# A DLRM tower on one core: the copies that build the a stack move from SyncE's queue to ScalarE's

## The chip, the cores and the metric

The kernel runs on one core of one Trainium2 chip. TensorE (PE) multiplies matrices, VectorE (DVE) and ScalarE (ACT) work on elements, GpSimd (POOL) gathers rows, SyncE (SP) issues transfers, and 16 DMA engines move the bytes. The metric is the device time of one execution in microseconds.

## The reference

A batch of 1024 samples looks up 39 embeddings of 16 floats each, in 39 tables. Two layers of a compressed interaction network follow, and a tower of three dense layers:

```python
z  = einsum('bmd,bnd->bdmn', X0, X0)      # 39 x 39 products for each sample and dim
X1 = z.reshape(b, d, 39*39) @ W0          # 128 outputs
z  = einsum('bmd,bnd->bdmn', X0, X1)      # 39 x 128 products
X2 = z.reshape(b, d, 39*128) @ W1         # 128 outputs
h  = concat([sum_d X1, sum_d X2, dense_ctx])       # 272
y  = relu(relu(h @ W_top1 + b_top1) @ W_top2 + b_top2) @ W_top3
```

All of it is in float32. Rows of small tables (18 of them in tile 0, 9 in the later tiles) are found by a matmul with a one-hot matrix (hot_sb), the others by indirect gathers.

## The kernel before, in words

The batch is cut into 8 tiles t of 128 samples, and each tile into 4 chunks q of 32 samples by 16 dims, which are 512 columns. Chunks are counted through as c = 4t + q, so 32 in all. For each tile the embeddings are turned to s_sb: fields on partitions (the 39 fields repeated three times and a bit), samples and dims along the free axis. Two tiles are held.

The 39 x 39 products of a chunk are made as 7 products of shifted stacks (s = 0 to 6, STEPS = 7). a_sb holds three copies of 39 fields, turned by 13, 0 and 26 rows; b_sb holds for each shift from 1 to 6 the 117 rows of s_sb that begin at this shift. [...] For each chunk these are 3 copies of 78 KB for a and 6 copies of 234 KB for b. Both buffers hold two chunks, so chunk c may be copied when the products of chunk c-2 are done: this is the wait on z_ready. At the first chunk of a tile there is also a wait on s_ready, for all four parts of s_sb.

What each engine does for chunk (t, q), each in the order written:

- SP (SyncE): the three a copies, the six b copies (those of shifts 1 and 2 count on one semaphore, the "early group", those of 3 to 6 on another, the "later group"); at q = 2 also the hot ids of a later tile.
- DVE: `product(t, q, s)` for s = 0 to 6, z_sb = b * a, into a ring of 7 slots, so it can run 7 products ahead of PE. At q = 2 it also does three selects of table rows (row_sb, row_hot_sb, block_sb, rows_sb), after products 3, 4 and 5.
- PE: `weigh(c, s)` sums the seven products into acc; after weigh(c, 0) it does `pair_sums(c-1)` (out in wide) and `turn_x`, which begin the second layer. In between stand the picks of small table rows for the next tile (q = 1), `turn_s` of the next tile (q = 2), and the matmuls of the last layers for the tiles before.
- ACT: `keep_x1g(c-1)` copies acc to x1g_sb, which pair_sums(c-1) waits for; `keep_g(c-1)` copies the result of pair_sums. Then, by q: at 0 `far` (distances for the one-hot matrix) and, from tile 2, `keep_h1` and `keep_h2`; at 1 `keep_y`; at 2 four `keep_s`, which write s_sb of the next tile; at 3 `keep_z2`.

pair_sums(c) waits for x1g_ready, and at q = 1 also for block_masked, that is until VectorE has read the picked rows out of the same banks:

```python
pe.wait_ge(x1g_ready, c + 1)
pe.wait_ge(xd_ready, c + 1)
wait(pe, g_ready, PARTS * c)
if q == 1 and t + 1 < TILES:
    pe.wait_ge(block_masked, banks_before(t + 2))
```

Here q is that of the chunk c that is summed; so the wait on block_masked stands in the chunk after, q = 2.

Of the kernel before, what the change touches and what calls it, by code (L numbers as in the profile page):

```python
# [33 lines left out]
FIELDS, DIM, BATCH, OUT = 39, 16, 1024, 128  # L34
TILE = 128
TILES = BATCH // TILE
CHUNKS = 4
COLS = TILE * DIM // CHUNKS
TURNS = (13, 0, 26)
# [46 lines left out]
def build(nc, ctx_t, ids, small_ids, hot_ids, tables, w0_mn, w0_nm, w1, wt1, wt1_rest, wt2, bt2, wt3,  # L86
# [10 lines left out]
    with ExitStack() as ctx:  # L97
# [134 lines left out]
        @block.sync  # L232
        def _(sp):
            sp.dma_start(ids_sb[:, :, :], ids.rearrange("(t p) f -> p t f", p=TILE)).then_inc(ids_in, 16)
            sp.dma_start(small_ids_sb[:, :], small_ids.to_broadcast([128, small * TILE])
                         ).then_inc(small_ids_in, 16)
            sp.dma_start(consts_sb[:, :], consts).then_inc(consts_in, 16)
            for f in range(small):
                sp.dma_start(small_table(f)[:, 0:BLOCK * DIM], tables[f].rearrange("(p h) d -> p (h d)", h=BLOCK)
                             ).then_inc(small_in, 16)  # L240
            sp.dma_start(wt1_ctx[:, :], wt1_rest).then_inc(ctx_in, 16)
            sp.dma_start(ctx_sb[:, :], ctx_t).then_inc(ctx_in, 16)
            sp.dma_start(ident_sb[:, :], ident).then_inc(ident_in, 16)
            for weights, dst in ((w0_mn, w0_sb), (w0_nm, w0_other)):
                short = weights.shape[0] - (STEPS - 1) * STACK
                sp.dma_start(dst[0:short, 0, :], weights[0:short, :]).then_inc(w0_in, 16)
                sp.dma_start(dst[:, 1:, :],
                             weights[short:, :].rearrange("(t p) o -> p t o", p=STACK)).then_inc(w0_in, 16)
            sp.dma_start(w1_sb[:, :, :], w1.rearrange("(m n) o -> n m o", n=OUT)).then_inc(top_in, 16)
            sp.dma_start(wt1_sb[:, :, :], wt1.rearrange("(c p) h -> p c h", p=128)).then_inc(top_in, 16)  # L250
            sp.dma_start(wt2_sb[:, :, :], wt2.rearrange("(c p) h -> p c h", p=128)).then_inc(top_in, 16)
            sp.dma_start(wt3_sb[:, :], wt3).then_inc(top_in, 16)
            sp.dma_start(bt2_sb[:, :], bt2).then_inc(bias_in, 16)

            def next_hot_ids(t):

                wait(sp, far_ready, t)
                sp.dma_start(hot_ids_sb[:, :], hot_ids[t - 1:t, :].to_broadcast([128, HOT * TILE])
                             ).then_inc(hot_ids_in, 16)

            def chunk(t, q):

                c = CHUNKS * t + q
                if q == 0:
                    sp.wait_ge(s_ready, 4 * (t + 1))
                wait(sp, z_ready, STEPS * (c - 1))
                columns = slice(PART * q, PART * (q + 1))
                for j, turned in enumerate(TURNS):
                    sp.dma_start(a_sb[j * FIELDS:(j + 1) * FIELDS, q % 2, :],  # L269
                                 s_sb[turned:turned + FIELDS, t % 2, columns, :].rearrange("r b d -> r (b d)")  # L270
                                 ).then_inc(a_in[q % 2], 16)
                for k in range(1, STEPS):
                    sp.dma_start(b_sb[:, q % 2, k - 1, :],  # L273
                                 s_sb[SHIFTS[k]:SHIFTS[k] + STACK, t % 2, columns, :].rearrange("r b d -> r (b d)")
                                 ).then_inc(b_in[q % 2][k >= B_GROUPS[1]], 16)

            next_hot_ids(1)
            for t, q in every_chunk:
                chunk(t, q)
                if q == 2 and t + 2 < TILES:  # L280
                    next_hot_ids(t + 2)
            sp.wait_ge(top_ready, 5 * TILES + 1)
            sp.dma_start(out, y_sb[:, :, :].rearrange("p j b -> p (j b)")).then_inc(stored, 16)
            sp.wait_ge(stored, 16)
# [151 lines left out]
        def _(act):  # L436
# [70 lines left out]
            def keep_y(t):  # L507
                act.wait_ge(top_done, 4 * t + 4)
                nc.scalar.copy(y_sb[:, t, :], top_ps[0:1, 0:TILE]).then_inc(top_ready, 1)  # L509

            def chunk(t, q):
                c = CHUNKS * t + q
                if c:
                    keep_x1g(c - 1)
                    keep_g(c - 1)
                if q == 0:
                    if t + 1 < TILES:
                        far(t + 1)
                    if t >= 2:
                        keep_h1(t - 2)  # L520
                        keep_h2(t - 2)
                if q == 1 and t >= 2:
                    keep_y(t - 2)
                if q == 2 and t + 1 < TILES:
                    for n in range(4):
                        keep_s(t + 1, n)
                if q == 3 and t >= 1:
                    keep_z2(t - 1)

            for n in (0, 2):  # L530
                keep_s(0, n)
            keep_context(CTX_EARLY, CTX_PARTS)
            for t, q in every_chunk:
                chunk(t, q)
# [254 lines left out]
```

## Time and profile before

| what | value |
|---|---|
| median of 3 runs | 473.02 us (472.47 to 473.86) |
| the profiled execution's own time | 476.71 us |
| its span, first to last instruction | 474.9 us |
| mean granted TensorE clock | 0.946 |
| PE busy | 425.2 us (90%) |
| DVE busy | 233.0 us (49%) |
| ACT busy | 141.1 us (30%) |
| POOL busy | 236.0 us (50%) |

Busy times are shares of the span. Instructions that issue transfers are not counted as busy, so SP has no row here; its queue is read from its own timeline. A granted clock of 1.0 is 2.4 GHz, 0.5 is 1.2 GHz.

### The profile page before, as it was taken

Reading aid. Unit: us, or ns where it says so; the run is one execution under the profiler, and the core shown is the slowest. Engines: PE = TensorE matmul, PEld = TensorE weight load, DVE = VectorE, ACT = ScalarE, POOL = GpSimd, SP = SyncE. Lnnn points to the kernel's source line nnn. Section 1 sums busy time; section 2 is a strip of 40 time slices with the busy share of each in tenths; the row PEclk is TensorE's granted clock in tenths of the full one; section 3 lists DMA queues with packets and bytes.
Section 4 is the critical chain, followed back from the end, with each engine's and each line's share of the span. In section 5 each row is a group of like instructions: output and inputs, shape, how many; then the busy total and the mean of one; then the engine's idle time right before and its main releaser. Section 6 shows DMA issues by size and latency. Waiting matters only on the chain.

```text
span 474.9 us, 9963 instructions
## 1 busy us (share of the span) xinstructions
PE 425.2 (90%) x4162; PEld 403.6 (85%) x4162; DVE 233.0 (49%) x403; ACT 141.1 (30%) x256; POOL 236.0 (50%) x235
## 2 busy tenths in 40 slices
PE   0476894999599999999999999999999999999786
PEld 0434894998599999999999999999999999999785
DVE  0372548354834566355736583459345844453000
ACT  2022022432222423233334324332424132432201
POOL 5777777777777777777477726773000000000000
PEclk9985596899789999999999999999999999999989
DMA  6594775267516750676056714672264317440000
GB/s 171 141 281 137 221 230 137 58 202 222 166 26 219 227 173 8 202 216 207 18 161 213 217 51 124 209 221 89 81 223 143 125 50 234 151 137 1 1 0 2
DMA packets 46032, 67.60 MB, mean 142 GB/s; under 512 B 9284, under 2 KB 17216, under 8 KB 45859
## 3 DMA queue, kind: packets, MB, share of 16 engines
q1 hardware_dynamic: 38595, 65.05, 42.9%
q0 software_dynamic: 7392, 1.91, 4.2%
q8 instruction: 33, 0.54, 0.5%
q14 instruction: 12, 0.10, 0.1%
HBM read 13.25 MB, written 0.00 MB: 28 GB/s over the span
## 4 chain that ended last, share of the span: by engine, by line
PE 66%; DVE 8%; DMA 7%; issue 6%; SPq 5%; POOL 4%; ACT 2%; DVEq 0%
PE acc L570 32%; PE top_ps L611 13%; PE wide L599 7%; DMA b_sb<-s_sb 5%; POOL rows_sb L293 4%; PE top_ps L633 4%; PE wide L551 3%; SPq L273 3%; DVE z_sb L380 3%; SPq L269 3%; DVE block_sb L333 3%; PE xg_ps L581 2%; PE top_ps L623 1%; PE top_ps L624 1%; DMA rows_sb<-in_tbl,ids_sb 1%
## 5 line engine op out<-in xcount | busy, mean ns | idle before, releaser
L293 POOL DMA_INDIRECT rows_sb<-in_tbl,ids_sb x231 | 235.8, 1021 | 90.3 <-issue 70.4
L570 PE MATMUL acc<-w_sb,z_sb 117*128 117x128 f32 (+1 forms) x1792 | 240.6, 284 | 2.6 <-DVE z_sb L380 2.6
L570 PEld LDWEIGHTS acc<-w_sb,z_sb 117*128 117x128 f32 (+1 forms) x1792 | 222.4, 198 | 7.5 <-ACT ctx_h L457 2.6
L380 DVE TENSOR_TENSOR z_sb<-b_sb,a_sb 117x512 f32<-117x512 f32 x192 | 131.5, 692 | 151.1 <-PE acc L570 98.5
L489 ACT COPY g_sb<-wide 128x320 f32<-128x320 f32 x128 | 76.7, 752 | 78.4 <-PE wide L599 78.4
L611 PE MATMUL top_ps<-g_sb,w_sb 128*128 128x128 f32 x624 | 82.4, 277 | 0.3 <-ACT y_sb L509 0.3
L611 PEld LDWEIGHTS top_ps<-g_sb,w_sb 128*128 128x128 f32 x624 | 76.5, 194 | 0.6 <-ACT y_sb L509 0.6
L480 ACT COPY x1g_sb<-acc 128x512 f32<-128x512 f32 x32 | 18.8, 587 | 106.8 <-PE acc L570 106.8
L599 PE MATMUL wide<-xd_sb,x1g_sb 32*128 32x80 f32 x1024 | 38.0, 287 | 11.9 <-DVE block_sb L333 11.7
L599 PEld LDWEIGHTS wide<-xd_sb,x1g_sb 32*128 32x128 f32 x1024 | 33.3, 194 | 16.1 <-issue 13.0
L380 DVE TENSOR_TENSOR z_sb<-s_sb,a_sb 78x512 f32<-78x512 f32 x32 | 21.9, 686 | 24.8 <-DMA a_sb<-s_sb 15.1
L339 DVE TENSOR_REDUCE rows_sb<-block_sb 128x48 f32<-128x480 f32 x27 | 26.1, 965 | 0.9
L473 ACT COPY s_sb<-wide 124x512 f32<-124x512 f32 x30 | 16.2, 588 | 30.2 <-PE wide L551 30.1
L633 PE MATMUL top_ps<-h_sb,wt_sb 128*128 128x128 f32 x128 | 19.0, 298 | 5.9 <-ACT h_sb L499 5.9
L633 PEld LDWEIGHTS top_ps<-h_sb,wt_sb 128*128 128x128 f32 x128 | 16.9, 208 | 7.3 <-ACT h_sb L499 7.3
L551 PE MATMUL wide<-ident_sb,rows_sb 128*124 128x128 f32 x128 | 18.5, 294 | 4.6 <-DVE rows_sb L360 4.6
L551 PEld LDWEIGHTS wide<-ident_sb,rows_sb 128*124 128x124 f32 x128 | 17.1, 191 | 5.9 <-issue 5.9
L668 PE MATMUL wide<-hot_tables,hot_sb 125*128 125x161 f32 (+1 forms) x126 | 20.9, 301 | 1.1 <-DVE hot_sb L313 1.1
L668 PE MATMUL wide<-hot_tables,early_hot 125*128 125x161 f32 (+1 forms) x18 | 5.2, 482 | 18.5 <-DMA rest_tables<-in_tbl 18.5
L668 PEld LDWEIGHTS wide<-hot_tables,early_hot 125*128 125x128 f32 (+1 forms) x18 | 4.8, 333 | 18.5 <-issue 18.5
L397 DVE TENSOR_TENSOR h_sum<-top_ps,ctx_h 128x512 f32<-128x512 f32 x8 | 5.5, 686 | 30.1 <-PE top_ps L624 30.1
L668 PEld LDWEIGHTS wide<-hot_tables,hot_sb 125*128 125x128 f32 (+1 forms) x126 | 17.9, 190 | 1.3 <-DVE hot_sb L313 1.3
(48 smaller groups left out, 189.5 us busy)
## 6 DMA issues: line engine op xcount, KB each, us to landing
b_sb<-s_sb SPq DMA_DIRECT2D x192, 234.0 KB
a_sb<-s_sb SPq DMA_DIRECT2D x96, 78.0 KB
hot_ids_sb<-in_hot_ids SPq DMA_DIRECT2D x7, 576.0 KB
rows_sb<-in_tbl,ids_sb POOLq DMA_INDIRECT x231
small_ids_sb<-in_small_ids SPq DMA_DIRECT2D x1, 1152.0 KB, 7.3
wt_sb<-in_wt SPq DMA_DIRECT2D x2, 512.0 KB, 9.8
rest_tables<-in_tbl SPq DMA_DIRECT2D x6, 78.1 KB
hot_tables<-in_tbl SPq DMA_DIRECT2D x5, 78.1 KB
```

The lines of the kernel that those rows point to most:

```text
L293: nc.gpsimd.indirect_dma_start(rows_sb[:, u, f * DIM:(f + 1) * DIM], None, tables[f], bass.IndirectOffsetOnAxis(ap=ids_sb[:, t, f:f + 1], ...
L339: nc.vector.tensor_reduce(rows_sb[:, t % 2, fields.start * DIM:fields.stop * DIM].rearrange("p (f d) -> p f d", d=DIM), block_sb[:, :, :, ...
L380: nc.vector.tensor_tensor(z_sb[0:rows, slot, :], shifted, a_sb[0:rows, q % 2, :], ALU.mult).then_inc(z_ready, 1)
L473: nc.scalar.copy(s_sb[:, t % 2, :, DS * n:DS * (n + 1)], wide[n][0:HEIGHT, :].rearrange("r (d b) -> r b d", d=DS)).then_inc(s_ready, 1)
L480: nc.scalar.copy(x1g_sb[:, c % 2, :, :], acc[c % 2][:, :].rearrange("p (g n) -> p g n", g=GROUPS)).then_inc(x1g_ready, 1)
L489: nc.scalar.copy(samples[:, r], wide[r][:, 0:GROUPS * PAIR * EXT].rearrange("n (g j m) -> n g j m", g=GROUPS, j=PAIR)).then_inc(g_ready, 1)
L551: last = nc.tensor.transpose(wide[n][0:HEIGHT, k * TILE:(k + 1) * TILE], rows[:, DS * n + k, :], ident_sb[:, :])
L570: last = nc.tensor.matmul(acc[c % 2][:, g * OUT:(g + 1) * OUT], z_sb[0:rows, slot, g * 128:(g + 1) * 128], w0_sb[0:rows, s, :], start=(s = ...
L599: last = nc.tensor.matmul(wide[r][:, g * PAIR * EXT:(g + 1) * PAIR * EXT], x1g_sb[part, c % 2, g, :], xd_sb[part, c % 2, g, :, :].rearrang ...
L611: last = nc.tensor.matmul(top_ps[:, 0:TILE], w1_sb[:, m, :], g_sb[:, t % 2, m, :], start=(m == 0), stop=(m == FIELDS - 1))
L633: last = nc.tensor.matmul(top_ps[:, k * TILE:(k + 1) * TILE], wt2_sb[:, n, k * 128:(k + 1) * 128], h1_sb[:, n, :], start=(n == 0), stop=(n ...
L668: last = nc.tensor.matmul(bank[:, j * WIDTH:(j + 1) * WIDTH], hot[0:lines[f], f * TILE:(f + 1) * TILE], small_table(f), start=True, stop=True)
```

## The change

The three a copies of a chunk leave SP's program. ScalarE issues them in a new function, `next_a`, with the same addresses, sizes and semaphores. It issues those of chunks 0 and 1 ahead of its loop, and those of chunk c + 2 at the end of its work for chunk c. The wait for free buffers is the same, on z_ready; the wait on s_ready stands ahead of every set.

```diff
@@ SP, chunk(t, q) @@
                 wait(sp, z_ready, STEPS * (c - 1))
                 columns = slice(PART * q, PART * (q + 1))
-                for j, turned in enumerate(TURNS):
-                    sp.dma_start(a_sb[j * FIELDS:(j + 1) * FIELDS, q % 2, :],
-                                 s_sb[turned:turned + FIELDS, t % 2, columns, :].rearrange("r b d -> r (b d)")
-                                 ).then_inc(a_in[q % 2], 16)
                 for k in range(1, STEPS):
@@ ACT @@
+            def next_a(c):
+
+                t, q = divmod(c, CHUNKS)
+                act.wait_ge(s_ready, 4 * (t + 1))
+                wait(act, z_ready, STEPS * (c - 1))
+                for j, turned in enumerate(TURNS):
+                    act.dma_start(a_sb[j * FIELDS:(j + 1) * FIELDS, q % 2, :],
+                                  s_sb[turned:turned + FIELDS, t % 2, PART * q:PART * (q + 1), :].rearrange("r b d -> r (b d)")
+                                  ).then_inc(a_in[q % 2], 16)
+
@@ ACT, chunk(t, q) @@
                 if q == 3 and t >= 1:
                     keep_z2(t - 1)
+                if c + 2 < CHUNKS * TILES:
+                    next_a(c + 2)

             for n in (0, 2):
                 keep_s(0, n)
+            next_a(0)
+            next_a(1)
             keep_context(CTX_EARLY, CTX_PARTS)
```

On SP, at the first three chunks of the program, the queue before reads (a "DMA" is an issue; the wait in brackets is what the issue waits for):

```order
L269 DMA a_sb<-s_sb 39x512 [waits s_ready]
L269 DMA a_sb<-s_sb 39x512 x2
L273 DMA b_sb<-s_sb 117x512 x6
L269 DMA a_sb<-s_sb 39x512 x3
L273 DMA b_sb<-s_sb 117x512 x6
L269 DMA a_sb<-s_sb 39x512 [waits z_ready]
L269 DMA a_sb<-s_sb 39x512 x2
L273 DMA b_sb<-s_sb 117x512 x6
```

The same place in the changed kernel, where chunks 0 and 1 follow each other without a wait:

```order
L258 DMA hot_ids_sb<-in_hot_ids 128x1152 [waits far_ready]
L269 DMA b_sb<-s_sb 117x512 [waits s_ready]
L269 DMA b_sb<-s_sb 117x512 x11
L269 DMA b_sb<-s_sb 117x512 [waits z_ready]
L269 DMA b_sb<-s_sb 117x512 x5
```

Twenty-seven issues became eighteen, and b's of chunk 0 stand first.

On ACT, before, from the first chunk of tile 2 (q = 0) to the second; the h_sb rows are keep_h1 and keep_h2, hot_sb is far, x1g_sb is keep_x1g:

```order
L480 COPY x1g_sb<-acc 128x512 [waits g_done,w0_done]
L489 COPY g_sb<-wide 128x4x2x40 [waits g_done]
L489 COPY g_sb<-wide 128x4x2x40 x3
L445 ACTIVATE hot_sb<-hot_ids_sb,consts_sb 128x1152 [waits blocks_picked,hot_ids_in]
L499 ACTIVATE h_sb<-h_sum 128x512 [waits h1_added]
L504 ACTIVATE h_sb<-top_ps,bt_sb 128x128 [waits top_done]
L504 ACTIVATE h_sb<-top_ps,bt_sb 128x128
L480 COPY x1g_sb<-acc 128x512 [waits g_done,w0_done]
```

The same place on ACT in the changed kernel, with the piece at q = 1 behind it:

```order
L495 ACTIVATE h_sb<-h_sum 128x512 [waits h1_added]
L500 ACTIVATE h_sb<-top_ps,bt_sb 128x128 [waits top_done]
L500 ACTIVATE h_sb<-top_ps,bt_sb 128x128
L513 DMA a_sb<-s_sb 39x512 [waits z_ready,s_ready]
L513 DMA a_sb<-s_sb 39x512 x2
L476 COPY x1g_sb<-acc 128x512 [waits g_done,w0_done]
L485 COPY g_sb<-wide 128x4x2x40 [waits g_done]
L485 COPY g_sb<-wide 128x4x2x40 x3
L505 COPY y_sb<-top_ps 1x128 [waits top_done]
L513 DMA a_sb<-s_sb 39x512 [waits z_ready,s_ready]
L513 DMA a_sb<-s_sb 39x512 x2
L476 COPY x1g_sb<-acc 128x512 [waits g_done,w0_done]
```

Three issues now stand between the chunk's own work and the next chunk's copy of acc.

## Rows read from the trace of the kernel before

**Rows 1.** The page's slices: granted TensorE clock, 40 slices of 11.9 us.

```profile
PEclk9985596899789999999999999999999999999989
```

**Rows 2.** The page's chain that ended last: share of the span by engine.

```profile
PE 66%; DVE 8%; DMA 7%; issue 6%; SPq 5%; POOL 4%; ACT 2%; DVEq 0%
```

**Rows 3.** Busy us by engine (count), clock, DMA share, GB/s, in steady state.

```profile
178.00:228.00 50.00, 49.58 (x523) 47.96 (x522) 28.64 (x51) 16.73 (x30) 38.41 (x39) 1.00 0.51 154
```

**Rows 4.** Waits: engine, line, waited for: us in total, times, longest.

```profile
PE wide L599 <- DVE block_sb L333: 11.7, 5, 6.0
...
PE top_ps L633 <- ACT h_sb L499: 5.9, 8, 2.9
...
PE wide L668 <- DVE hot_sb L313: 1.1, 1, 1.1
```

**Rows 5.** PE's timeline in the ramp: start us, us, what [idle before]; L599 is pair_sums.

```profile
77.81 2.01 PE L599 MATMUL wide<-xd_sb,x1g_sb 32*128 32x80 f32 x32 [5.99 <-DVE block_sb L333]
...
91.30 1.13 PE L599 MATMUL wide<-xd_sb,x1g_sb 32*128 32x80 f32 x32
...
125.84 2.01 PE L599 MATMUL wide<-xd_sb,x1g_sb 32*128 32x80 f32 x32 [5.22 <-DVE block_sb L333]
```

**Rows 6.** SP's queue in the ramp: start us, us, what.

```profile
41.78 2.53 SPq L269 DMA_DIRECT2D a_sb<-s_sb  x3
44.35 4.79 SPq L273 DMA_DIRECT2D b_sb<-s_sb  x6
...
89.38 2.35 SPq L269 DMA_DIRECT2D a_sb<-s_sb  x3
...
97.05 3.12 SPq L269 DMA_DIRECT2D a_sb<-s_sb  x3
```

**Rows 7.** DVE's timeline in the ramp: products (L380) and the last select.

```profile
54.05 2.54 DVE L380 TENSOR_TENSOR z_sb<-b_sb,a_sb 117x512 f32<-117x512 f32 x4 [3.29 <-DMA b_sb<-s_sb]
...
70.84 0.69 DVE L380 TENSOR_TENSOR z_sb<-b_sb,a_sb 117x512 f32<-117x512 f32 x1 [3.67 <-DMA b_sb<-s_sb]
...
77.00 0.66 DVE L333 TENSOR_TENSOR block_sb<-wide,row_hot_sb 128x480 f32<-128x480 f32 x1
```

**Rows 8.** Windows as in rows 3: ramp, behind the second stall, tail.

```profile
46.00:70.00 24.00, 21.61 (x164) 20.73 (x165) 12.05 (x20) 4.57 (x7) 18.96 (x17) 0.73 0.72 221
50.00:52.00 2.00, 1.79 (x8) 1.79 (x9) 0.76 (x2) 0.00 (x0) 1.45 (x2) 0.50 0.78 248
72.00:76.00 4.00, 0.00 (x0) 0.00 (x0) 3.86 (x8) 0.00 (x0) 3.04 (x4) 0.99 0.86 235
...
124.00:134.00 10.00, 8.16 (x62) 7.97 (x63) 5.83 (x13) 2.37 (x4) 7.56 (x9) 0.50 0.24 61
...
451.00:454.00 3.00, 2.55 (x12) 2.55 (x13) 0.00 (x0) 0.40 (x1) 0.00 (x0) 0.56 0.00 0
```

**Rows 9.** Timelines of ACT and of PE's pair_sums in steady state.

```profile
187.50 1.07 ACT L473 COPY s_sb<-wide 124x512 f32<-124x512 f32 x2 [0.70 <-PE wide L551]
...
200.95 0.27 ACT L495 COPY z_sb<-top_ps 128x128 f32<-128x128 f32 x1 [5.06 <-PE top_ps L611]
...
213.83 0.62 ACT L504 ACTIVATE h_sb<-top_ps,bt_sb 128x128 f32<-128x128 f32 x2 [3.04 <-PE top_ps L633]
214.72 0.59 ACT L480 COPY x1g_sb<-acc 128x512 f32<-128x512 f32 x1 [0.27 <-PE acc L570]
...
192.30 1.13 PE L599 MATMUL wide<-xd_sb,x1g_sb 32*128 32x80 f32 x32
...
204.42 1.13 PE L599 MATMUL wide<-xd_sb,x1g_sb 32*128 32x80 f32 x32
...
215.50 1.13 PE L599 MATMUL wide<-xd_sb,x1g_sb 32*128 32x80 f32 x32
```

**Rows 10.** Issues by source line on SP's queue: ns min/median/max, first and last start.

```profile
L269 SPq DMA_DIRECT2D a_sb<-s_sb x96: 743/756/1882, 41.8 to 415.0; - x96
...
L258 SPq DMA_DIRECT2D hot_ids_sb<-in_hot_ids x7: 430/549/1156, 33.7 to 311.3; - x7
```

## The prediction

> **What bounds the kernel now.** The slices come first: TensorE's granted clock is at its upper level (2.4 GHz) in nearly every slice from 60 us on, but falls back twice in the first third [rows 1]. The chain of waits is two thirds TensorE, with a transfer of b_sb and SP's queue holding the next shares [rows 2]. So there are two regimes. In steady state TensorE is busy 49.6 of 50 us [rows 3], and whatever stalls it by a microsecond costs a microsecond. In the ramp (tiles 0 and 1, to about 126 us) SP, the copies and VectorE run the chain: among the waits, TensorE stands 11.7 us before pair_sums, for block_sb [rows 4]. Two of the five waits make nearly all of it, 5.99 and 5.22 us [rows 5].
>
> Both long stalls have one cause. SP issues nine copies per chunk, at about 0.8 us each: three in 2.53 us, six in 4.79 us, 7.4 us with the gap [rows 6]. VectorE's product (chunk 2, shift 3) cannot start before b's later group has landed, at 70.84 us; the three selects behind it end 6.8 us later (77.00 + 0.66), and pair_sums(1) starts at 77.81 [rows 5, 7]. Chunk 6 repeats it, with pair_sums(5) at 125.84. After each stall TensorE comes back at its lower level (1.2 GHz): in 124 to 134 us it is granted 0.50 over 8.2 busy us [rows 8]. The first stall is followed by the same [rows 1].
>
> **What the change does to the ramp.** SP loses three of nine issues, so a chunk's b copies need 4.8 us of it instead of 7.4. The a copies run beside them on ScalarE. They start no earlier by condition: both versions wait for the products of chunk c-2.
>
> The moved bytes stay: 0.234 MB of a and 1.404 MB of b per chunk, 1.638 MB. SP offered that in 7.4 us, at 222 GB/s; the 16 engines moved 221 GB/s from 46 to 70 us at a share of 0.72, and 248 in the best short window [rows 8]. With b alone at 0.8 us per 0.234 MB, SP offers 293 GB/s, so the engines become the limit. I take 235 GB/s, the rate of 72 to 76 us, when SP had just stopped and a backlog drained [rows 8]; 221 and 248 are the bounds. The fixed part I calibrate on before: from the first issue (41.78) to b(2)'s landing (70.84) are 29.1 us, in which b(0) to b(2), a(0) to a(3) and the 0.59 MB of hot ids moved, 5.74 MB, or 26.0 us at 221: 3.1 us are left. Some 1.4 us of them are the head in which only a's 0.234 MB are offered in 2.5 us, and that goes; I take 2.4, with 3.1 and 1.7 as bounds.
>
> First stall: three chunks are 4.914 MB, 20.9 us at 235. With 2.4 the landing is at 41.78 + 23.3 = 65.1; the selects end 6.8 later, 71.9, and pair_sums(1) starts near 72.1 instead of 77.81: **5.7 us**. TensorE is there in time: it stood from 71.8 before, and is earlier now. (Bounds: 3.8 at 221 and 3.1; about 7.5 at 248 and 1.7, where TensorE's own arrival limits.) The stall shrinks to some 3 us, so I let the slow clock after it stay.
>
> Second stall: the copies of tile 1 are released at T = 89.38 [rows 6]. There ScalarE now issues a(4) behind its last keep_s, 2.4 us, ahead of keep_x1g(2), so that copy (0.59 us) ends at T + 3.0, and pair_sums(2), at 91.30 or T + 1.9 before [rows 5], is late by 1.1 us. Three chunks later b(6) lands at T + 23.3, selects end T + 30.1. TensorE reached pair_sums(5) at 125.84 - 5.22 = T + 31.2; the 1.1 us just added and the 1.1 us wait for hot_sb [rows 4], also late data, cancel. So it does not stall, and starts at T + 31.2 instead of T + 36.5: **5.2 us** (4.3 at 221 and 3.1). The slow clock behind that stall goes with it: 8.2 busy us at half, **4.1 us**.
>
> Ramp: 5.7 + 5.2 + 4.1 = 15.0 us gained, bounds 12.2 and 20.9 (the latter if the first slow clock goes too).
>
> **What it does to ScalarE in steady state.** 96 issues at a median of 0.756 us [rows 10] come to it, 2.36 us per chunk with the gaps. Its average load hides them; its order does not. The issue stands at the end of ScalarE's chunk, ahead of the next keep_x1g, which frees pair_sums on TensorE. Four places:
> - q = 0, tiles 2 to 7. keep_h2 ends at 213.83 + 0.62 = 214.45; keep_x1g follows at 214.72, pair_sums at 215.50 [rows 9]. Now the issues run 214.48 to 216.84, the copy (0.59) to 217.46, pair_sums at 217.5. TensorE is in order and has nothing ahead of it: **2.0 us** of stall, six times, 12.0 us.
> - q = 1: keep_y follows the first copies of the chunk, while the next keep_x1g waits for its last weigh; hidden by ScalarE's idle time between.
> - q = 2, from tile 1: the last keep_s ends at 188.57, issues end at 190.96, the copy at 191.6, against pair_sums at 192.30 [rows 9]: hidden by 0.7 us.
> - q = 3: keep_z2 ends at 201.22, the copy now at 204.25, against 204.42 [rows 9]: just hidden. Here a(13) is issued until 203.6, and TensorE wants its product only around 214, ahead of pair_sums at 215.50: 10 us, twice what b(0) took from its last issue to its landing. Free.
>
> No row shows an issue on ScalarE. Bounds: an issue of 0.43 us, the cheapest of another copy on SP's queue [rows 10], makes the first place 1.0 us, 6.0 in all. SP's dear set, 3.12 us for three [rows 6], makes it 2.8 there and 0.6 at q = 3: 20.4. I take SP's median, the same copy with the same shapes.
>
> The start costs nothing: the last two keep_context copies wait behind six issues, so TensorE's first weigh slips 1 us, but shift 3 of chunk 0 waits for b until after 52 us anyway (54.05 before [rows 7]).
>
> **Sum.** -15.0 + 12.0 = -3.0 us. The profiled execution took 476.71 us for a span of 474.9, so 473.7 would be its successor; the median of the timed runs is 473.02, 3.7 below the profiled one, so 470.0.
>
> **A rule against it.** In 46 to 70 us the engines moved 221 GB/s and SP issued at its full pace [rows 6, 8]. The Trainium skill, "DMA: Bandwidth & Descriptors", section "Issuing engines are not separate DMA queues", says that all queues run on the same 16 engines and that issuing from several saves only the sequencer's issue time, usually small beside the transfer. By that rule the ramp would keep its pace, and the sum would be 480.2 instead of 470.0 (the first rival); here issue time is not small, 0.8 us against about 1 us per copy, and the trace cannot decide between the two.
>
> **The rivals.**
> 1. *The DMA engines hold the pace* (0.17). Landings keep their spacing, only the head start of 2.4 us counts, once in each tile; both stalls and slow clocks stay. Gain 4.8, cost 12.0: 480.2. For it: 4.9 us from b(0)'s last issue (44.35 + 4.79) to its landing (54.05) [rows 6, 7], as behind a backlog. Against: the same engines did 235 to 248.
> 2. *The 2.0 us stalls drop the clock* (0.12), the other side. At the tail TensorE's longest wait for h_sb, 2.9 us, was followed by granted 0.56 from 451 to 454 us [rows 4, 8], 1.3 us lost. Six such are 8: 478. It decides from 0.5 us lost per stall on. Against: that wait was longer.
> 3. *Issues of SP and ScalarE exclude one another* (0.10). At q = 2 both are released by the same keep_s: a's three take six slots, 4.75 us, 1.7 us of stall, six times; at q = 0 SP is released 1 us into a's issues, 1.3 us more, six times. That is 18, with most of the ramp's gain lost: about 500. The Trainium skill, "Perfetto Trace Analysis", section "DMA Instruction — HWDGE (DVE, Sync)", describes a shared descriptor generator that is locked for each instruction; no row here has two such queues at once.
> 4. *The ramp gains more* (0.18): 248 GB/s, and the first stall too short for the clock to fall: 20.9 - 12.0, 464.
>
> **Numbers.** The forecast has 0.43, and by its bounds reaches from 464 to 474. Below 0.3% (1.4 us) this measurement can hardly tell a change from none. Faster by more: 0.30 of the forecast's 0.43 and rival 4, 0.48. Same: 0.13. Slower: rivals 1 to 3, 0.39. The range 462 to 482 holds all but rival 3 and half of the tails.
>
> **What would show it.** SP's queue: six issues per chunk, about 4.8 us. b(2)'s product near 65 us, the second wait for block_sb gone, PEclk full past 100 us. ScalarE: a group of 96 issues of 0.76 us. TensorE: a new wait of 2.0 us on x1g_sb in six tiles, none at q = 2 and 3 except 1.1 us in tile 0. It is wrong if b(2) lands near 70 us, if that wait is not near 12 us in total, or if the clock falls behind it.

## The result, and the profile after

| | median us | lowest to highest | ratio to before, 95% |
|---|---|---|---|
| before | 473.44 (4 runs) | 472.47 to 474.51 | 1 |
| changed | 494.93 (4 runs) | 493.22 to 496.05 | 1.045 (1.0411 to 1.0489) |

The change costs 21.5 us, where a gain of 3 was forecast. Executions more than 1.5% above a kernel's fastest count as slow; the ratios, here and below, leave them out, the medians do not. The profiled execution of the changed kernel took 494.76 us for a span of 493.0, at a mean granted clock of 0.917 (0.946 before). Line numbers have moved: pair_sums is L609, keep_x1g L476, keep_h2 L500, next_a's issues L513, the product L376, b's copies L269.

The page's slices of granted clock and the chain, which answer to [rows 1, 2]:

```profile
PEclk9975697899999799979999899989997999989989
PE 67%; DMA 7%; SPq 5%; issue 5%; DVE 5%; POOL 4%; ACTq 3%; ACT 3%; DVEq 0%
```

Before, the clock was 9 in every slice from 13 to 38; now six of these show 7 or 8 (14, 18, 23, 27, 31 and 36), one for each of tiles 2 to 7, and issues on ScalarE ("ACTq") have come into the chain.

The waits (engine, line, waited for: total us, times, longest) show what stands at those places, against [rows 4]:

```profile
PE wide L609 <- ACT x1g_sb L476: 9.4, 7, 1.8
PE wide L609 <- DVE block_sb L329: 4.0, 2, 3.0
PE acc L580 <- ACT ctx_h L453: 4.8, 1, 4.8
DVE z_sb L376 <- DMA a_sb<-s_sb: 82.9, 21, 7.4
```

The wait for block_sb fell from 11.7 to 4.0 us. A wait of pair_sums for keep_x1g, which did not exist, is 9.4 us. VectorE's wait for a is long, 82.9 us (15.1 before), but VectorE has idle time; the first experiment tells whether it matters.

TensorE's pair_sums(1) to (6) in the ramp, and then pair_sums(11) to (13) and (16) in steady state, of which (12) and (16) are those at q = 0, against [rows 5, 9] (start, us, what, [idle before]):

```profile
75.53 2.01 PE L609 MATMUL wide<-xd_sb,x1g_sb 32*128 32x80 f32 x32 [3.00 <-DVE block_sb L329]
89.03 1.13 PE L609 MATMUL wide<-xd_sb,x1g_sb 32*128 32x80 f32 x32 [1.29 <-issue]
98.54 1.13 PE L609 MATMUL wide<-xd_sb,x1g_sb 32*128 32x80 f32 x32
106.42 1.13 PE L609 MATMUL wide<-xd_sb,x1g_sb 32*128 32x80 f32 x32
119.60 1.13 PE L609 MATMUL wide<-xd_sb,x1g_sb 32*128 32x80 f32 x32 [0.97 <-DVE block_sb L329]
134.44 1.13 PE L609 MATMUL wide<-xd_sb,x1g_sb 32*128 32x80 f32 x32
...
200.71 1.13 PE L609 MATMUL wide<-xd_sb,x1g_sb 32*128 32x80 f32 x32
213.33 1.30 PE L609 MATMUL wide<-xd_sb,x1g_sb 32*128 32x80 f32 x32 [1.47 <-ACT x1g_sb L476]
229.50 1.13 PE L609 MATMUL wide<-xd_sb,x1g_sb 32*128 32x80 f32 x32
...
267.50 1.13 PE L609 MATMUL wide<-xd_sb,x1g_sb 32*128 32x80 f32 x32 [1.47 <-ACT x1g_sb L476]
```

Before, pair_sums(5) and pair_sums(6) were at 125.84 and 142.77, so at the end of the ramp the changed kernel is 8.3 us ahead. After that it loses. At q = 0 it waits 1.47 us, and the next pair_sums comes 16.17 us later, where 13.1 is the time at full speed. A tile, from 213.33 to 267.50, takes 54.17 us; before it took 49.5.

ScalarE at the same place, against [rows 9] ("ACTq" rows are its issues):

```profile
210.12 0.37 ACT L500 ACTIVATE h_sb<-top_ps,bt_sb 128x128 f32<-128x128 f32 x1 [3.04 <-PE top_ps L643]
210.18 0.79 ACTq L513 DMA_DIRECT2D a_sb<-s_sb  x1
210.38 0.36 ACT L500 ACTIVATE h_sb<-top_ps,bt_sb 128x128 f32<-128x128 f32 x1
211.00 1.60 ACTq L513 DMA_DIRECT2D a_sb<-s_sb  x2
212.69 0.59 ACT L476 COPY x1g_sb<-acc 128x512 f32<-128x512 f32 x1 [1.95 <-PE acc L580]
```

Three issues end at 212.60, and only then keep_x1g starts. The row names acc as the releaser, but from 211.86 (213.33 - 1.47) TensorE stood still; what held the copy is the queue ahead of it. Without the issues it could have started 0.27 us behind keep_h2 [rows 9], near 211.0. It is 1.7 us late, and for 1.47 of them TensorE has nothing to do.

What follows the stall is read from windows (length, busy us of PE, PEld, DVE, ACT, POOL with counts, clock, DMA share, GB/s), with the same 50 us as [rows 3] ahead of them:

```profile
178.00:228.00 50.00, 48.27 (x462) 46.35 (x462) 24.07 (x41) 15.28 (x28) 38.97 (x37) 0.93 0.52 153
213.00:215.00 2.00, 1.67 (x36) 1.53 (x36) 0.00 (x0) 0.30 (x2) 1.70 (x2) 0.79 0.62 192
215.00:216.00 1.00, 1.00 (x6) 0.92 (x6) 0.00 (x0) 1.00 (x2) 0.70 (x2) 0.50 0.75 217
220.00:221.00 1.00, 1.00 (x5) 1.00 (x5) 0.69 (x1) 0.00 (x0) 0.69 (x2) 0.51 0.55 153
221.00:222.00 1.00, 1.00 (x10) 1.00 (x10) 0.00 (x0) 0.00 (x0) 0.70 (x1) 1.00 0.44 130
```

From about 214.6 to 221 TensorE is busy without a gap at its lower level, 1.2 GHz. These 6.4 us at half speed are the 3.1 lost (16.17 - 13.1): twice the stall that came before them.

Over all, pair_sums(6) to pair_sums(31) took 304.70 us before (142.77 to 447.47) and 331.29 after (134.44 to 465.73): 26.6 us more. Six stalls are 9.1 of them (five of 1.47, one of 1.77). The other 17.5 come behind the stalls: 16.9 are in the intervals from these six pair_sums to the next ones, with the clock low, 3.0 to 3.1 in five of them and 1.5 in one. With the ramp's 8.3 and 0.2 at the end: 26.6 - 8.3 - 0.2 = 18.1, the difference of the spans. (By medians it is 21.5; the profiled execution of before was one of its longer ones.)

### The profile page after: what moved, and what is told of

The parts are those of the page before. It is cut to its first block, busy times and chain, and to the rows that moved or that the text cites. A ratio compares the mean times of both kernels' runs of the same rounds, so it can differ in the third digit from the quotient of the medians.

```text
span 493.0 us, 9993 instructions
## 1 busy us (share of the span) xinstructions
PE 438.1 (89%) x4162; PEld 412.7 (84%) x4162; DVE 232.0 (47%) x403; ACT 141.8 (29%) x256; POOL 243.1 (49%) x235
## 4 chain that ended last, share of the span: by engine, by line
PE 67%; DMA 7%; SPq 5%; issue 5%; DVE 5%; POOL 4%; ACTq 3%; ACT 3%; DVEq 0%
PE acc L580 31%; PE top_ps L621 14%; PE wide L609 7%; SPq L269 5%; DMA b_sb<-s_sb 4%; POOL rows_sb L289 4%; PE top_ps L643 4%; PE wide L561 3%; ACTq L513 3%; PE wide L678 2%; PE xg_ps L591 2%; DVE z_sb L376 2%; PE top_ps L652 1%; PE top_ps L633 1%; DMA rows_sb<-in_tbl,ids_sb 1%
## 5 line engine op out<-in xcount | busy, mean ns | idle before, releaser
L289 POOL DMA_INDIRECT rows_sb<-in_tbl,ids_sb x231 | 242.9, 1052 | 88.7 <-issue 69.9
L580 PE MATMUL acc<-w_sb,z_sb 117*128 117x128 f32 (+1 forms) x1792 | 248.4, 290 | 4.8 <-ACT ctx_h L453 4.8
L580 PEld LDWEIGHTS acc<-w_sb,z_sb 117*128 117x128 f32 (+1 forms) x1792 | 229.9, 204 | 10.6 <-ACT ctx_h L453 6.3
L376 DVE TENSOR_TENSOR z_sb<-b_sb,a_sb 117x512 f32<-117x512 f32 x192 | 131.4, 690 | 109.4 <-PE acc L580 92.0
L376 DVE TENSOR_TENSOR z_sb<-s_sb,a_sb 78x512 f32<-78x512 f32 x32 | 22.0, 687 | 84.2 <-DMA a_sb<-s_sb 82.9
L476 ACT COPY x1g_sb<-acc 128x512 f32<-128x512 f32 x32 | 18.8, 586 | 132.5 <-PE acc L580 115.6
L609 PE MATMUL wide<-xd_sb,x1g_sb 32*128 32x80 f32 x1024 | 39.1, 293 | 15.3 <-ACT x1g_sb L476 9.4
L609 PEld LDWEIGHTS wide<-xd_sb,x1g_sb 32*128 32x128 f32 x1024 | 34.2, 199 | 20.1 <-ACT x1g_sb L476 11.0
L678 PE MATMUL wide<-hot_tables,hot_sb 125*128 125x161 f32 (+1 forms) x126 | 22.1, 313 | 0.0
L678 PEld LDWEIGHTS wide<-hot_tables,hot_sb 125*128 125x128 f32 (+1 forms) x126 | 19.5, 204 | 0.0
```

The costliest lines, as they stand in the source:

```text
L289: nc.gpsimd.indirect_dma_start(rows_sb[:, u, f * DIM:(f + 1) * DIM], None, tables[f], bass.IndirectOffsetOnAxis(ap=ids_sb[:, t, f:f + 1], ...
L376: nc.vector.tensor_tensor(z_sb[0:rows, slot, :], shifted, a_sb[0:rows, q % 2, :], ALU.mult).then_inc(z_ready, 1)
L476: nc.scalar.copy(x1g_sb[:, c % 2, :, :], acc[c % 2][:, :].rearrange("p (g n) -> p g n", g=GROUPS)).then_inc(x1g_ready, 1)
L580: last = nc.tensor.matmul(acc[c % 2][:, g * OUT:(g + 1) * OUT], z_sb[0:rows, slot, g * 128:(g + 1) * 128], w0_sb[0:rows, s, :], start=(s = ...
L609: last = nc.tensor.matmul(wide[r][:, g * PAIR * EXT:(g + 1) * PAIR * EXT], x1g_sb[part, c % 2, g, :], xd_sb[part, c % 2, g, :, :].rearrang ...
L678: last = nc.tensor.matmul(bank[:, j * WIDTH:(j + 1) * WIDTH], hot[0:lines[f], f * TILE:(f + 1) * TILE], small_table(f), start=True, stop=True)
```

## Experiments

The theory (A): what costs is the order on ScalarE. Three issues stand ahead of keep_x1g at q = 0, TensorE stalls, and the stall brings its clock down. The rival (B): two engines' transfers disturb one another, so that copies come late; the stall is only where it shows. Beside these stands the question why the ramp gained 8 us and not 15.

**1. The issues of q = 0 one place earlier.** From tile 2 on they stand between keep_h1 and keep_h2, where ScalarE waits for TensorE anyway.

```diff
                     if t >= 2:
                         keep_h1(t - 2)
+                        next_a(c + 2)
                         keep_h2(t - 2)
...
-                if c + 2 < CHUNKS * TILES:
+                if c + 2 < CHUNKS * TILES and not (q == 0 and t >= 2):
                     next_a(c + 2)
```

> The changed kernel with one thing moved: at q = 0 of tiles 2 to 7 ScalarE issues its three a copies between keep_h1 and keep_h2, where it waits some 3 us for TensorE, instead of behind keep_h2. Queues, bytes and the number of issues stay. Theory A (order: the issues ahead of keep_x1g stall TensorE by 1.5 to 1.8 us at q = 0, and the granted clock then falls to 1.2 GHz for 6.5 us; 54.1 us per tile instead of 49.5, six times): the waits of pair_sums on x1g_sb in tiles 2 to 7 vanish, the clock stays at its upper level, tiles take 49.5 us, and the time is that of the change less 27.7, about 467, below the kernel before. Theory B (copies from two queues disturb each other or land too late, wherever ScalarE issues them; VectorE waits 82.9 us for a_sb in the changed kernel): little changes, 488 to 495.

Measured: 468.26 us, ratio to before 0.9841 (0.9752 to 0.993). On ScalarE, and on TensorE behind it:

```profile
204.63 2.42 ACTq L513 DMA_DIRECT2D a_sb<-s_sb  x3
208.24 0.62 ACT L500 ACTIVATE h_sb<-top_ps,bt_sb 128x128 f32<-128x128 f32 x2 [3.04 <-PE top_ps L644]
209.13 0.58 ACT L476 COPY x1g_sb<-acc 128x512 f32<-128x512 f32 x1 [0.27 <-PE acc L581]
```

```profile
209.91 1.14 PE L610 MATMUL wide<-xd_sb,x1g_sb 32*128 32x80 f32 x32
223.00 1.14 PE L610 MATMUL wide<-xd_sb,x1g_sb 32*128 32x80 f32 x32
```

The same transfers are issued by the same two engines; the stall is gone, the next pair_sums comes 13.1 us later, and tiles take 49.5 us. The loss of 21.5 is a gain of 5.9. VectorE still waits 61.2 us for a, and in steady state it costs nothing.

**2 and 3. The change for one part of the program only.** In next_a and on SP, chunks are split: ScalarE issues a for c < 8 (the ramp) and SP for the others, or the other way round.

```diff
@@ SP, chunk(t, q), ahead of b's copies (second kernel: c >= 8) @@
+                if not (c < 8):
+                    for j, turned in enumerate(TURNS):
+                        sp.dma_start(a_sb[...], s_sb[...]).then_inc(a_in[q % 2], 16)
@@ ACT, next_a @@
+                if not (c < 8):
+                    return
```

> The change only in tiles 0 and 1: ScalarE issues the a copies of chunks 0 to 7, SP those of chunks 8 to 31 as before. Theory A: the ramp's gain stays (pair_sums(6) at 134.4 us instead of 142.8, 8.3 us) and nothing is lost behind it: 465. Theory B: the same gain, since the disturbance would come later. If the ramp's gain in the profile is only a shift that the steady state takes back: 473.

> The other half: SP issues the a copies of chunks 0 to 7 as before, ScalarE those of chunks 8 to 31. At q = 0 of tile 2 it issues those of chunk 10, so all six places at q = 0 are there. Theory A: 473.4 + 27.7, about 501, with a wait on x1g_sb of 1.5 to 2 us and a half clock in six tiles. Theory B: also near 501, by waits of VectorE for a_sb instead. With the run of tiles 0 and 1 the two parts should add to the change's +21.5 (-8 and +28, with 1 or 2 us to spare).

Measured: the ramp alone 470.53 us, ratio 0.9869 (0.9799 to 0.9939); steady state alone 498.5, ratio 1.0508 (1.0439 to 1.0577). From 474.17 that is -3.6 and +24.3, together +20.7 against +21.5 for the whole change. The second kernel also showed something that had not been asked. Its profiled execution is the shortest of four (495.3; the longest 501.28). Two windows around stalls of 1.47 us, in tiles 3 and 5:

```profile
215.00:227.00 12.00, 10.53 (x110) 9.82 (x110) 6.60 (x13) 3.07 (x6) 9.35 (x9) 1.00 0.55 168
317.00:329.00 12.00, 10.53 (x85) 9.30 (x84) 3.61 (x6) 3.21 (x6) 9.05 (x10) 0.72 0.57 167
```

The first three stalls left the clock full (tiles of 51.1 us), the last three did not (54.1 and 54.4). So a stall of this length does not always bring the clock down; in the changed kernel it did in six of six, once for about half as long.

**4 and 5. The stall without the transfers.** The kernel before, with copies into an unused tile (pad_sb) on ScalarE behind keep_h2, each waiting for the one ahead of it: four (2.57 us) or two (1.27 us).

```diff
                         keep_h2(t - 2)
+                        for n in range(4):
+                            wait(act, padded, 4 * (t - 2) + n)
+                            nc.scalar.copy(pad_sb[:, :], ctx_h1[:, 0, 0:512]).then_inc(padded, 1)
```

> The kernel before, no transfer moved; at q = 0 of tiles 2 to 7 ScalarE does four more copies of 128x512 (about 0.6 us each) into a scratch tile behind keep_h2, where the change put its issues. Theory A (the order on ScalarE alone stalls TensorE, and the clock falls behind the stall): a stall of 2.1 to 2.4 us ahead of pair_sums and some 3.1 us lost at half clock, six times: 473.4 + 31 to 33, about 505. If the stall counts and the clock holds: 473.4 + 13, 487. Theory B (two queues disturb each other): a delay of ScalarE without a second queue costs next to nothing, 473 to 476.

> As the kernel with four more copies, but with two, so ScalarE is late by some 1.3 us and TensorE by about 1.0. Theory A with the clock falling at this length too: 6 x (1.0 + 3.1), 498. If 1.0 us is too short for it (the kernel before held its clock over a wait of 1.1 us): 473.4 + 6, 479 to 480.

Measured: four copies 499.09 us against 473.96 over four executions, from 494.12 to 503.3; the two shorter ones (494.12 and 496.44) are 20.2 and 22.5 us above. Two copies 477.63, ratio 1.0075 (1.0034 to 1.0115). With four, the stalls are 1.87 us; the clock holds behind the first two, falls for half as long behind the third and fully behind the last three. The second stall on TensorE's timeline, and windows behind the second and the fourth:

```profile
215.83 1.13 PE L604 MATMUL wide<-xd_sb,x1g_sb 32*128 32x80 f32 x32 [1.87 <-ACT x1g_sb L482]
```

```profile
217.00:229.00 12.00, 11.91 (x102) 11.30 (x106) 8.61 (x18) 3.06 (x6) 9.13 (x10) 1.00 0.45 134
320.00:332.00 12.00, 11.83 (x94) 10.78 (x95) 4.39 (x9) 2.71 (x6) 7.67 (x8) 0.72 0.48 143
```

With two, the stalls are 0.57 us and the clock stays full in all six tiles; among TensorE's waits:

```profile
PE wide L604 <- ACT x1g_sb L482: 3.4, 6, 0.6
```

No transfer was moved here, and a loss of the change's size is there: from pair_sums(6) to pair_sums(31) the profiled execution takes 326.90 us (139.28 to 466.18), 22.2 more than before, where the changed kernel took 26.6 more. With experiment 1 this settles A against B for the steady state. The two doses cost differently: six stalls of 0.57 cost 3.7 us, about their own length; six of 1.87, 11.2 in all, cost 22.2, twice theirs.

**6 and 7. What holds the ramp of the kernel before.** SP's a copies of chunks 2 to 7 are first made small (16 of 512 columns, as many issues), then left out (VectorE waits for s_ready in their place, in an edit not shown).

```diff
+                few = 1 if 2 <= c < 8 else PART
                 for j, turned in enumerate(TURNS):
-                    sp.dma_start(a_sb[j * FIELDS:(j + 1) * FIELDS, q % 2, :],
+                    sp.dma_start(a_sb[j * FIELDS:(j + 1) * FIELDS, q % 2, 0:few * DIM],
```

```diff
-                for j, turned in enumerate(TURNS):
+                for j, turned in enumerate(TURNS) if not 2 <= c < 8 else ():
```

> The kernel before, but in chunks 2 to 7 each of SP's three a copies moves 16 of 512 columns; a_sb keeps other columns of earlier chunks, so those products are not the reference's. Issues stay, 1.36 MB of 9.8 MB go. Ramp bound by SP's issues (my step on the ramp): nothing moves, 472 to 475, b(2)'s product near 70.8 us and chunk 6's near 118.9. Ramp bound by the bytes in the DMA engines (first rival): 0.226 MB per chunk less at 225 GB/s, 1 us per chunk, so 2 to 3 us ahead of each of the two stalls, 468 to 470.

> The kernel before without any a copy in chunks 2 to 7 (a_sb stays as of chunks 0 and 1, so these products are not the reference's; VectorE waits on s_ready in their place). Bound by SP's issues: its chunk falls to 4.8 us and the ramp gains all that the change could have gained without ScalarE, 10 us or more, 460 to 464. Bound by bytes: as with the tiny copies, 468 to 470.

Measured: small copies 474.54 us, ratio 0.9991 (0.9962 to 1.002); no copies 463.12, ratio 0.9742 (0.967 to 0.9814). Without a's bytes nothing is won; without a's issues 10.8 us are. So SP's issue time, not the DMA engines, set the pace of the ramp before. These 10.8 are what six chunks without a's issues on SP gain when nobody issues them elsewhere (those of chunks 0 and 1 stay). In that kernel SP's issues of b stand close, twelve in 11.58 us, and pair_sums(5), the second row, does not wait (5.22 us before):

```profile
52.08 11.58 SPq L273 DMA_DIRECT2D b_sb<-s_sb  x12
```

```profile
116.05 1.13 PE L601 MATMUL wide<-xd_sb,x1g_sb 32*128 32x80 f32 x32
```

**8. The context's copies ahead of the second set.** Experiment 1, with keep_context's last copies between next_a(0) and next_a(1). keep_context copies ctx_h, the context's share of the tower's first layer, out of the banks of acc; in the changed kernel TensorE's first weigh waited 4.8 us for it.

```diff
             next_a(0)
-            next_a(1)
             keep_context(CTX_EARLY, CTX_PARTS)
+            next_a(1)
```

> The changed kernel with the issues of q = 0 between keep_h1 and keep_h2, and with the a copies of chunk 1 issued behind the last two keep_context copies instead of ahead of them. If TensorE's late first weigh (it stood 4.8 to 7.2 us for ctx_h in the three runs with six issues at the start) carries into the ramp: 2 us or more below the kernel that only has the issues between, about 465. If the landing of b(2) sets the first stall anyway, as my prediction has it: the same, 466 to 469, with the first weigh some 3 us earlier.

Measured: 470.07 us, ratio 0.9894 (0.9845 to 0.9944), no better than experiment 1. The first weigh, on TensorE's timeline, still starts only at 50.76 us (51.05 in the changed kernel), now waiting for the first product; and that, on VectorE's, waits for a(0):

```profile
50.76 2.04 PE L581 MATMUL acc<-w_sb,z_sb 78*128 78x128 f32 x8 [6.59 <-DVE z_sb L376]
```

```profile
49.93 0.69 DVE L376 TENSOR_TENSOR z_sb<-s_sb,a_sb 78x512 f32<-78x512 f32 x1 [7.96 <-DMA a_sb<-s_sb]
```

So late context stood in front of late a, and was not what held the first weigh.

**9. All issues behind keep_x1g.** In every chunk the a copies of chunk c + 1 are issued between keep_x1g(c-1) and keep_g(c-1), so nothing stands ahead of keep_x1g, but the lead is one chunk (the start as in experiment 8).

```diff
                     keep_x1g(c - 1)
+                    if c + 1 < CHUNKS * TILES:
+                        next_a(c + 1)
                     keep_g(c - 1)
...
-                if c + 2 < CHUNKS * TILES:
-                    next_a(c + 2)
```

> All of ScalarE's issues behind keep_x1g: in chunk c it does keep_x1g(c-1), the three issues for chunk c + 1, keep_g(c-1); keep_context as in the kernel with chunk 1's issues behind it. No issue can then stand ahead of the copy that pair_sums waits for, so no wait on x1g_sb in tile 0 either (1.3 us before pair_sums(2)). The copies go out up to a chunk later. If a chunk's lead is enough: at or below the kernel with the issues between, 463 to 467. If the later a copies hold up VectorE in the ramp, where chunks take 8 us: 470 to 474, with waits of VectorE for a_sb and of TensorE for z_sb.

Measured: 524.49 us (516.73 to 529.44), ratio 1.095 (1.0879 to 1.1021). VectorE waits for a in 24 places, and here it reaches TensorE, by the selects behind the late products:

```profile
PE wide L609 <- DVE block_sb L329: 20.3, 6, 7.3
DVE z_sb L376 <- DMA a_sb<-s_sb: 150.8, 24, 9.8
```

One of the 24, on ScalarE's queue and on VectorE:

```profile
231.20 2.48 ACTq L513 DMA_DIRECT2D a_sb<-s_sb  x3
```

```profile
238.58 0.69 DVE L376 TENSOR_TENSOR z_sb<-s_sb,a_sb 78x512 f32<-78x512 f32 x1 [6.75 <-DMA a_sb<-s_sb]
```

The issues end at 233.68, and the product starts 4.9 us later. With a lead of two chunks that way is hidden in experiment 1, with one it is not; an issue on ScalarE has to be early and yet out of keep_x1g's way.

**10. The ramp with both orders mended.** Experiment 2, with experiment 8's order at the start, and a(4) issued behind keep_x1g(2), because pair_sums(2) had waited 1.3 us.

```diff
                     keep_x1g(c - 1)
+                    if c == 3:
+                        next_a(4)
                     keep_g(c - 1)
...
+                if c + 2 < CHUNKS * TILES and c != 2:
                     next_a(c + 2)
```

> ScalarE issues a only for tiles 0 and 1, chunk 1's behind keep_context and chunk 4's behind keep_x1g(2); SP issues all others. Theory A: all of the change's gain without any of its six stalls and without the 1.3 us in tile 0: 463 to 466. If ScalarE's issues in steady state still help when nothing waits for them, the kernels with the issues between or behind are faster than this one.

Measured: 468.56 us, ratio 0.9873 (0.9826 to 0.992). The wait at pair_sums(2) is gone, and one of 1.28 us stands at pair_sums(4) in its place. In the profile pair_sums(6) starts at 132.19 (134.44 in the changed kernel), 13.2 us behind pair_sums(5), but the median is that of experiment 1. pair_sums(5), with its stall:

```profile
118.98 1.13 PE L618 MATMUL wide<-xd_sb,x1g_sb 32*128 32x80 f32 x32 [0.99 <-DVE block_sb L334]
```

**11. Small a copies on ScalarE.** Experiment 8 with 16 of 512 columns in chunks 2 to 7, as in experiment 6.

> As the kernel with chunk 1's issues behind keep_context, but each of ScalarE's a copies in chunks 2 to 7 moves 16 of 512 columns (these products are not the reference's). The kernel before without any a copy there took 463.1. If the ramp falls short of that because a's bytes share the DMA engines with b's: about 463. If it falls short because issues on two queues slow each other: as with the full copies, 466 to 469.

Measured: 466.05 us, ratio 0.9817 (0.9776 to 0.9858), against 0.9894 (0.9845 to 0.9944) with full copies. On SP the bytes had cost nothing; beside SP they seem to: 4.0 us by medians, by intervals that just overlap.

**12. a(0) first, from SP.** Experiment 10, with SP issuing a(0) ahead of b, so that ScalarE begins with chunk 1.

```diff
-                if not (c < 8):
+                if not (1 <= c < 8):
```

> As the kernel in which ScalarE issues a only for tiles 0 and 1, but SP issues the a copies of chunk 0, ahead of b, as before; ScalarE's begin with chunk 1, so those of chunks 1 to 7. In the three kernels with a(0) on ScalarE it landed some 8 us after its first issue, beside b's copies, where the kernel before needed 4.2 us, and the first product began near 50 us instead of 46. If this late a(0) holds back the whole ramp: first product near 46, b(2)'s product 1 to 3 us earlier, 463 to 466. If b(2)'s landing is set by SP's own 18 issues and the bytes, the head start of 2.4 us that a(0) gave up is missing: no change or 1 to 2 us more, 468 to 471.

Measured: 467.67 us, ratio 0.99 (0.9851 to 0.9948). The first product is back at its old time, but the ones behind b(0) are not earlier:

```profile
45.74 0.69 DVE L381 TENSOR_TENSOR z_sb<-s_sb,a_sb 78x512 f32<-78x512 f32 x1 [4.21 <-DMA a_sb<-s_sb]
50.89 1.29 DVE L381 TENSOR_TENSOR z_sb<-b_sb,a_sb 117x512 f32<-117x512 f32 x2 [4.46 <-DMA b_sb<-s_sb]
55.00 2.53 DVE L381 TENSOR_TENSOR z_sb<-b_sb,a_sb 117x512 f32<-117x512 f32 x4 [2.82 <-DMA b_sb<-s_sb]
```

By the medians, then, late a(0) was not what kept the ramp from gaining more. The profiled executions say less clearly so: pair_sums(6) is at 128.53, 3.7 us ahead of experiment 10's, of which the end of the program takes 2.3 back (below). Experiments 1, 2, 8, 10 and 12 beat the kernel before by 1.0 to 1.6%; their intervals do not tell them apart, and the first is the smallest edit.

## Why the prediction was wrong

**The step that failed: six stalls of 2.0 us, 12.0 in all, with the clock holding.** The place, the number and the reason were right: pair_sums at q = 0 in tiles 2 to 7 waits for keep_x1g behind three issues. The stall is even shorter, 1.47 us, because ScalarE's first issue starts at 210.18, before keep_h2's second half at 210.38, so only two of three stand after it. But the term is 26.6 us, not 12.0: the stalls are 9.1, and the clock, which was to hold, fell behind them and makes most of another 17.5. The prediction had this as its second rival, at 0.12 and 478 us. It sized it at 1.3 us per stall from a slow stretch of 3 us at the tail [rows 8]; in the middle of a tile the work is dense, and the slow stretch lasts 6.4 us: 3.1 lost. Experiments 4 and 5 show the mechanism with no transfer moved. The argument against the rival, that the wait at the tail was longer (2.9 us), did not bear: 1.47 us is enough in most tiles. The rows had no stall between 1.1 and 2.9 us in dense work, so nothing in them said what one of 2.0 would do; taking the clock to hold had no row behind it.

**The ramp: 15.0 forecast, 8.3 in the profile.** By its three terms:

| term | forecast | measured | how |
|---|---|---|---|
| up to pair_sums(1) | 5.7 | 2.3 | 77.81 - 75.53 |
| from there to pair_sums(5) | 5.2 | 4.0 | 48.03 before, 44.07 after |
| pair_sums(5) to (6), slow clock | 4.1 | 2.1 | 16.93 before, 14.84 after |

The first term's rate was about right, its bytes were not, and a wait is missing. First the window that answers to [rows 8]; then what the DMA engines moved from the first issue (42.30) to b(2)'s product (68.54); then SP's queue, as a whole, from the first b copy of chunk 2, and at that copy before (its first three); then ScalarE's, against [rows 6]; last that product, against [rows 7]:

```profile
46.00:70.00 24.00, 18.94 (x158) 18.04 (x158) 13.46 (x24) 5.24 (x8) 19.30 (x16) 0.77 0.79 233
```

```profile
DMA packets 3413, 5.65 MB, mean 215 GB/s; under 512 B 604, under 2 KB 854, under 8 KB 3410
```

```profile
42.30 21.07 SPq L269 DMA_DIRECT2D b_sb<-s_sb  x18
```

```profile
57.43 5.94 SPq L269 DMA_DIRECT2D b_sb<-s_sb  x6
```

```profile
60.10 2.39 SPq L273 DMA_DIRECT2D b_sb<-s_sb  x3
```

```profile
42.31 7.58 ACTq L513 DMA_DIRECT2D a_sb<-s_sb  x6
```

```profile
68.54 0.70 DVE L376 TENSOR_TENSOR z_sb<-b_sb,a_sb 117x512 f32<-117x512 f32 x1 [1.15 <-DMA b_sb<-s_sb]
```

The engines moved 233 GB/s where 235 was taken (222, 236, 225 and 231 in experiments 1, 2, 8 and 10, which begin much alike). But until b(2) was there they moved 5.65 MB, and the forecast counted 4.914: the fixed part had been calibrated with hot ids and the next chunk's copies among the bytes, and these were then left out. The missing 0.74 MB are 3.2 us at 233, nearly all of 68.54 - 65.1 = 3.4. The sum also left out a wait that the prediction itself names: chunk 2's copies wait for the products of chunk 0. These end at 57.41 (54.87 + 2.54), later than before (54.05 + 2.54), as b(0)'s later group lands no sooner. So SP stands for 1.1 us (56.34 to 57.43) and begins chunk 2's b at 57.43, 2.7 us ahead of the 60.10 before; 2.3 of them reach the product. Bytes and this wait give nearly the same time, and no run separates them.

The other two terms lost to the clock again. The stall of 1.1 us foreseen at pair_sums(2) is 1.29, but pair_sums(3) comes 9.51 us later instead of 7.88, 1.6 lost; and pair_sums(5), for which no stall was forecast, waits 0.97 and is followed by 14.84 us, where 13.2 is the full-speed time (experiment 10, 118.98 to 132.19). Neither fall had to come: at pair_sums(2) the same 1.29 us in experiments 1, 2, 8 and 11 left the clock full (7.88 or 7.89 to the next), and so did 0.99 at pair_sums(5) in experiment 10.

How much of the 8.3 is the change is less sure than the row looks: pair_sums(7), in kernels whose ramp is that of before, starts at 154.90 in the execution profiled for before, at 153.68, 151.41 and 153.30 in experiments 3, 4 and 5. By medians the ramp gives 3.6 to 6.2 us (experiments 1, 2, 10, 12). These hold the scatter of the program's end too: from pair_sums(31) to the last instruction the profiled executions take 27.2 to 27.4 us (before, changed, experiments 1, 5, 8, 10), 28.4 to 28.5 (3, 4, 9) or 29.4 to 29.7 (2, 6, 7, 11, 12), by how long the clock stays low there, which no edit touches.

**SP's issues: wrong in the ramp.** Six issues per chunk came true, "about 4.8 us" did not while both queues work hard: eighteen take 21.07 us, of which 1.1 are the wait above, so 1.1 each; chunk 2's six take 5.94. (A slip in reading [rows 2]: VectorE's 8% stands ahead of the transfers' 7%. The sum does not use it.)

**The start: larger than said, with little effect.** TensorE's first weigh slipped by 4.3 us (46.77 to 51.05), not 1: a(0), now beside b's copies, was there for its product at 49.70, not 45.94. But shift 3 came at 54.87 instead of 54.05, and pair_sums(0) 0.7 us later.

**q = 1, 2 and 3 hidden: right.** Of the seven waits for x1g_sb six are those at q = 0 and one of 0.29 us is in the ramp. keep_x1g at q = 2 of tile 2 starts at 187.53, behind three issues from 184.89, and pair_sums is at 188.59 without a wait; at q = 3 it starts at 199.82 for 200.71.

**Rival 1, the engines hold the pace: wrong for the kernel before.** Experiments 6 and 7 put the pace with SP's issues. The Trainium skill, "DMA: Bandwidth & Descriptors", section "Issuing engines are not separate DMA queues", says that issuing from several engines saves only the issue time, usually small beside the transfer. The runs disagree with "small" here, 10.8 us for 18 issues left out. They agree with its other half, that all queues share the same 16 engines: with the second queue the rate is 222 to 236 GB/s, no more than the 235 without a's copies in experiment 7, and SP's issues lengthen.

**Rival 3, issues exclude one another: not borne out in steady state, though its time, about 500, is the nearest.** At q = 2 both engines are released at 184.89; ScalarE's three issues take 2.54 us, not the 4.75 of six alternating slots, while SP's first three are over by 187.31, when its fourth begins. All 96 of ScalarE's have a median of 0.785 us. Its queue at q = 2, SP's from the fourth issue on, and the group of all ScalarE's issues (ns min/median/max):

```profile
184.89 2.54 ACTq L513 DMA_DIRECT2D a_sb<-s_sb  x3
```

```profile
187.31 9.31 SPq L269 DMA_DIRECT2D b_sb<-s_sb  x9
```

```profile
L513 ACTq DMA_DIRECT2D a_sb<-s_sb x96: 777/785/2180, 42.3 to 435.5; - x96
```

The Trainium skill, "Perfetto Trace Analysis", section "DMA Instruction — HWDGE (DVE, Sync)", describes a shared generator locked for each instruction; no lengthening of ScalarE's issues by it shows in these rows. A time that fits is no evidence for its cause.

**Rival 4, a larger gain in the ramp: not seen.** The ramp gained 8.3 us in the profile, where it wanted 20.9.

**Open.** Why a stall of 1.47 us leaves the clock full in three tiles of experiment 3 and not in the others was not found; the place in the tile, the stall and the work behind it are the same. It is open in the same way for the stalls of 0.97 to 1.29 us in the ramp.

## What to carry to other kernels

A DMA issue on a compute engine is an instruction in its order: place it where the engine waits anyway, and look at what stands behind it, above all a copy that frees TensorE. Price a stall of TensorE by its length and by the dense work behind it at half clock; here 1.5 us cost 4.4 on average in the changed kernel, and 1.6 where the clock held (experiment 3, tiles of 51.1 instead of 49.5). When a rate is calibrated on a stretch, the forecast must carry the same bytes as the calibration.

## What the runs showed of the hardware

- In the middle of dense work, stalls of 0.57 us never brought TensorE's clock down (6 of 6 full). Stalls of 0.97 and 1.29 us did in the changed kernel, for about 3 us, and did not at the same places in experiments 1, 2, 8, 10 and 11. Stalls of 1.47 to 1.87 us did in most places (six of six in the changed kernel, three of six in experiment 3, four of six in experiment 4); the slow stretch lasted about 6.5 us, in two places half of it.
- A SBUF to SBUF copy's issue takes 0.785 us on ScalarE (median), as on SP (0.756); with both queues starting together 1.26 on ScalarE (six in 7.58) and some 1.1 on SP (eighteen in 21.07, less a wait of 1.1).
- ScalarE's issue starts while its ACTIVATE ahead still runs: 210.18 against 210.12 + 0.37.
- From 46 to 70 us the 16 engines moved 222 to 236 GB/s where ScalarE issued a (the changed kernel and experiments 1, 2 and 8 to 12), 235 without a (experiment 7), and 221 to 225 where SP issued everything (before and experiments 3 to 5).
